# Fourier products moved from before and behind stage 1 into its first three chunks, with x loaded first

**Profile.** One profiled execution on the slowest core, in us unless ns is written; L12 is line 12 of the kernel. 1 busy time (PEld: TensorE's weight loads), 2 busy tenths in 40 slices (PEclk: granted clock), 3 DMA queues, 4 the chain that ended last, 5 costly groups with the idle time before them and its releaser, 6 DMA issues.

```text
span 461.5 us, 14553 instructions
## 1 busy us (share of the span) xinstructions
PE 416.9 (90%) x5610; PEld 277.5 (60%) x5610; DVE 333.7 (72%) x666; ACT 273.4 (59%) x680; POOL 271.3 (59%) x394
## 2 busy tenths in 40 slices
PE   2889999799575699999999999989999999999994
PEld 1745555355342366776667667656777676677653
DVE  7687777784678357787788878876788888765553
ACT  1355555535200356777777777765877877788833
POOL 6015444343400257777677767775778777789933
PEclk9999999999875579999999999998999999999999
DMA  7727779999699919879889898794987986518101
GB/s 221 180 56 218 244 219 265 325 272 280 196 167 201 203 37 162 164 143 159 178 166 165 179 170 142 165 185 102 164 162 165 190 158 125 160 49 274 54 13 46
DMA packets 86088, 77.59 MB, mean 168 GB/s; under 512 B 8835, under 2 KB 82948, under 8 KB 86020
## 3 DMA queue, kind: packets, MB, share of 16 engines
q1 hardware_dynamic: 80164, 70.73, 68.7%
q10 hardware_dynamic: 5856, 5.94, 6.5%
HBM read 54.81 MB, written 21.57 MB: 166 GB/s over the span
## 4 chain that ended last, share of the span: by engine, by line
PE 63%; DVE 4%; DMA 3%; issue 2%; ACT 1%; POOL 0%; POOLq 0%; SPq 0%; ACTq 0%; DVEq 0%
PE psV L816 15%; PE psB L803 15%; PE psA L773 7%; PE psY L896 7%; PE psY L856 7%; PE psA L780 3%; PE psT L863 3%; DMA q_st<-shiftT 3%; DVE nmax L925 2%; PE psX L871 2%; PE psX L846 1%; PE psX L907 1%; PE psA L880 1%; PE psA L791 1%; ACT squares L1083 0%
## 5 line engine op out<-in xcount | busy, mean ns | idle before, releaser
L1099 ACT ACTIVATE prob<-psB 128x512 f32<-128x512 f32 x256 | 139.6, 598 | 68.0 <-PE psB L803 67.5
L925 DVE TENSOR_REDUCE nmax<-psA 128x4 f32<-128x768 f32 x120 | 114.5, 955 | 53.4 <-PE psA L780 53.1
L1186 POOL TENSOR_SCALAR_AFFINE_SELECT prob<-prob 128x512 f32<-128x512 f32 x128 | 81.5, 637 | 85.7 <-ACT prob L1099 85.2
L803 PE MATMUL psB<-q_st,k_st 113*128 113x128 bf16 (+1 forms) x1024 | 82.2, 224 | 4.4 <-DMA q_st<-shiftT 2.9
L816 PE MATMUL psV<-prob,v_st 128*17 128x128 f32 x2048 | 83.9, 279 | 0.9 <-issue 0.9
L1190 POOL TENSOR_SCALAR_AFFINE_SELECT prob<-prob 128x512 f32<-128x512 f32 x128 | 84.4, 659 | 0.0
L803 PEld LDWEIGHTS psB<-q_st,k_st 113*128 113x128 bf16 (+1 forms) x1024 | 59.2, 99 | 32.7 <-issue 25.0
L432 POOL TENSOR_TENSOR part<-left,part 128x1024 bf16<-128x1024 f32 x16 | 34.0, 2128 | 46.7 <-DVE part L361 46.7
L816 PEld LDWEIGHTS psV<-prob,v_st 128*17 128x17 f32 x2048 | 46.7, 97 | 23.4 <-issue 19.9
L773 PE MATMUL psA<-k_st,q_st 49*64 49x192 bf16 x960 | 45.2, 265 | 11.9 <-DVE nmax L925 6.8
L773 PEld LDWEIGHTS psA<-k_st,q_st 49*64 49x64 bf16 x960 | 18.2, 107 | 42.3 <-issue 42.2
(11 more groups left out here) (151 smaller groups left out, 679.6 us busy)
## 6 DMA issues: line engine op xcount, KB each, us to landing
k_st<-k_parts SPq DMA_DIRECT2D x26, 288.0 KB
v_st<-v_rows SPq DMA_DIRECT2D x16, 408.0 KB, 7.5
q_parts<-part SPq DMA_DIRECT2D x16, 384.0 KB, 3.9
k_parts<-part SPq DMA_DIRECT2D x8, 768.0 KB, 4.3
q_st<-q_parts SPq DMA_DIRECT2D x26, 192.0 KB
k_st<-k_parts SPq DMA_DIRECT2D x26, 192.0 KB
v_rows<-vrow SPq DMA_DIRECT2D x8, 544.0 KB, 6.5
xin<-in_L_attn_x SPq DMA_DIRECT2D x33, 128.0 KB, 4.9
```

Source lines behind the costliest of these rows:

```text
L803: op = nc.tensor.matmul(b["psB"][u % 2][:, c:c + P], k_st[0:K_PROB[2 * u // HG], r, 2 * u + hh, (j + t) * P:(j + t + 1) * P], q_st[0:K_PRO ...
L925: nc.vector.tensor_reduce(out=nmax[:, fp, j, :].rearrange("p (a h) -> p a h", a=2)[:, :, 2 * g:2 * g + 2], in_=psum[:, :, 0:2 * AW].rearra ...
L1099: nc.scalar.activation(prob[:, g, 2 * (u % 2):2 * (u % 2) + 2, :, :].rearrange("p h t n -> p (h t n)"), b["psB"][u % 2][:, :], ACT.Exp).th ...
L1186: nc.gpsimd.affine_select(out=prob[:, g, :, 0, :], in_=prob[:, g, :, 0, :], pattern=[[0, 4], [-1, P]], compare_op=ALU.is_ge, fill=0.0, bas ...
```

**Starting point.**

- time, median of 2 runs: 461.82 us
- profiled execution, its own time: 463.23 us
- span of the profile: 461.5 us
- TensorE busy (PE): 416.9 us, 90%
- VectorE busy (DVE): 333.7 us, 72%
- ScalarE busy (ACT): 273.4 us, 59%
- GpSimd busy (POOL): 271.3 us, 59%
- mean granted TensorE clock: 0.955 of full

**Computes.**

```python
x = x + layernorm(attention(layernorm(x), Wq, bq, Wk, bk, Wv, bv, Wo, bo))
x = x + layernorm(real(ifft(fft(layernorm(x)) @ (w_re + 1j * w_im))) + bias)
# attention: softmax(q k^T / 4, allowed where |i - j| <= 64 or i == 0 or j == 0) v, then @ Wo + bo
```

**Patch.** SyncE loads x's first chunk, the identity and Wq and Wk first; the five tables of the Fourier products come behind the biases, Wv and x's second chunk. From then on x is loaded three chunks ahead instead of two. GpSimd raises one value to a power of its own kind ahead of clearing tiles, does chunk 0's power (rstd) before the long clearings, and takes one of VectorE's two clearings of k_st; VectorE does the other behind the first norm. The first Fourier products run in chunk 0 and are copied by ScalarE, the second in chunk 1, and the centring in chunk 2. Waits for the padding and the constants move from before chunk 0 to chunk 3.

```diff
@@ SyncE
         def body(c, par, use, last):
-            if not last:
-                load(c + 2, par)
+            if c + 3 < N1:
+                load(c + 3, 1 - par)
...
-        for name, src in (("wre", "w_re"), ("cosm", "cos_d"), ("nsin", "nsin_d"), ("wim", "w_im"), ("sinm", "sin_d")):
-            fetch(b[name][:, :, :], b[src].rearrange(rows, p=P), "im_in" if name in ("wim", "sinm") else "re_in")
-            if name == "cosm":
-                load(0, 0)
+        load(0, 0)
         fetch(b["ident"][:, :], b["ident_d"], "ident_in")
+        for i, src in enumerate(("Wq", "Wk")):
+            fetch(w_plain[:, i, 0:DC, :], b[src].rearrange(rows, p=P), "weights_in")
...
         load(1, 1)
+        for name, src in (("wre", "w_re"), ("cosm", "cos_d"), ("nsin", "nsin_d"), ("wim", "w_im"), ("sinm", "sin_d")):
+            fetch(b[name][:, :, :], b[src].rearrange(rows, p=P), "tables_in")
...
+        load(2, 0)
@@ VectorE
         def body(c, par, use, last):
             if c == N1 - 3:
                 centre_weights()
+            if c == 2:
+                centre_rows()
             if not (last and par == 1):
                 norm(c + 1, 1 - par, use + par)
+            if c == 2:
+                centre_columns()
...
-        gap(nc.vector, b["k_st"], 0)
-        gap(nc.vector, b["k_st"], 1)
         norm(0, 0, 0)
...
-        for i, dst in enumerate((b["grT"], b["giT"])):
-            dve.wait_ge(s["g_done"], i + 1)
-            for o in range(DC):
-                nc.vector.tensor_copy(dst[:, o, :], psG[i][o][:, 0:D]).then_inc(s["g_copied"], 1)
...
+        gap(nc.vector, b["k_st"], 0)
@@ GpSimd
+        pool.wait_ge(s["half_set"], 1)
+        nc.gpsimd.tensor_tensor(rs1[:, :], b["minus_half"][:, :], b["minus_half"][:, :], ALU.mult).then_inc(s["half_set"], 1)
...
+        pool.wait_ge(s["half_set"], 2)
+        rstd(0)
         gap(nc.gpsimd, b["q_st"], 0)
         gap(nc.gpsimd, b["q_st"], 1)
-        pool.wait_ge(s["half_set"], 1)
-        rstd(0)
+        gap(nc.gpsimd, b["k_st"], 1)
@@ ScalarE
+                if c == 0 and w == 0:
+                    for i, dst in enumerate((b["grT"], b["giT"])):
+                        act.wait_ge(s["g_done"], i + 1)
+                        nc.scalar.copy(dst[:, :, :].rearrange("p c n -> p (c n)"), b["psA"][:, i, :]).then_inc(s["g_copied"], 1)
+                if c == 1 and w == 0:
+                    act.wait_ge(s["m_done"], 1)
+                    nc.scalar.activation(b["mff"][:, :, :].rearrange("p c n -> p (c n)"), b["psA"][:, 0, :], ACT.Identity,
+                                         scale=1.0 / D).then_inc(s["m_set"], 1)
+                if c == EARLY and w == 0:
+                    act.wait_ge(s["pads_out"], 16 * 4)
+                    act.wait_ge(s["consts_in"], 16 * 10)
@@ TensorE
+                if w == 0 and c < 3:
+                    (fourier_first, fourier_second, column_sums)[c]()
+            if c == 0:
+                pe.wait_ge(s["g_copied"], 2)
+            if c == 1:
+                pe.wait_ge(s["m_set"], 1)
+            if c == 2:
+                pe.wait_ge(s["m_set"], 2)
             if not (last and par == 1):
                 turn(c + 1, 1 - par)
...
+        def fourier_first():
+
+            wre, wim, cosm, sinm, nsin = (b[n] for n in ("wre", "wim", "cosm", "sinm", "nsin"))
+            pe.wait_ge(s["tables_in"], 16 * 5)
+            for g, factors in enumerate(((cosm, sinm), (nsin, cosm))):
+                for o in range(DC):
+                    terms = [(w, factor, c) for w, factor in zip((wre, wim), factors) for c in range(DC)]
+                    for n, (w, factor, c) in enumerate(terms):
+                        op = nc.tensor.matmul(b["psA"][:, g, o * D:(o + 1) * D], w[:, c, o * P:(o + 1) * P], factor[:, c, :],
+                                              start=(n == 0), stop=(n == len(terms) - 1))
+                op.then_inc(s["g_done"], 1)
+
+        def fourier_second():
+
+            pe.wait_ge(s["g_copied"], 2)
+            for o in range(DC):
+                terms = [(gT, f, c) for gT, f in ((b["grT"], b["cosm"]), (b["giT"], b["nsin"])) for c in range(DC)]
+                for n, (gT, f, c) in enumerate(terms):
+                    op = nc.tensor.matmul(b["psA"][:, 0, o * D:(o + 1) * D], gT[:, c, o * P:(o + 1) * P], f[:, c, :],
+                                          start=(n == 0), stop=(n == len(terms) - 1))
+            op.then_inc(s["m_done"], 1)
+
+        def column_sums():
+
+            pe.wait_ge(s["ones_set"], 2)
+            pe.wait_ge(s["m_rows"], DC)
+            for c in range(DC):
+                op = nc.tensor.matmul(b["psA"][:, 0, 0:D], b["ones"][:, :], b["mff"][:, c, :], start=(c == 0), stop=(c == DC - 1))
+            op.then_inc(s["m_cols"], 1)
...
-        pe.wait_ge(s["wv_in"], 32)
-        pe.wait_ge(s["g_copied"], 2 * DC)
@@ TensorE, stage 2
-        terms = [(o, i, c) for o in range(DC) for i in range(2) for c in range(DC)]
         for m in range(LEAD):
             for g in range(NG):
                 maxima(0, m, g, (b["psA"], b["psB_both"])[g % 2], 1)
-                if m == 0:
-                    for o, i, c in terms[2 * g:2 * g + 2]:
-                        gT, f = ((b["grT"], b["cosm"]), (b["giT"], b["nsin"]))[i]
-                        mm = nc.tensor.matmul(b["psX"][:, o * D:(o + 1) * D], gT[:, c, o * P:(o + 1) * P], f[:, c, :],
-                                              start=(i + c == 0), stop=(i == 1 and c == DC - 1))
-            if m == 0:
-                mm.then_inc(s["m_done"], 1)
-        pe.wait_ge(s["q0_set"], 2)
-        pe.wait_ge(s["m_rows"], DC)
-        for c in range(DC):
-            op = nc.tensor.matmul(b["psY"][:, 0:D], b["ones"][:, :], b["mff"][:, c, :], start=(c == 0), stop=(c == DC - 1))
-        op.then_inc(s["m_cols"], 1)
```

More of the change, by code:

```diff
@@ L218, in stage1 @@
         "v_done", "part1_done", "left_done", "part2_done", "part3_done", "v_copied", "ones_set", "zeros_set", "gap_set", "half_set", "bias_set", "ordered", "h0_set", "rows_done", "row0_set", "prod_done", "first_sum", "first_set",
-        "gs_copied", "sums_done", "means_done", "centred", "rows_in", "g_done", "g_copied",
-        "ident_in", "re_in", "im_in", "weights_in", "bias_in", "wv_in", "consts_in", "pads_out", "passed")}
+        "gs_copied", "sums_done", "means_done", "centred", "rows_in", "g_done", "g_copied", "m_done", "m_set", "m_rows", "m_cols", "row_sums", "row_means",
+        "ident_in", "tables_in", "weights_in", "bias_in", "wv_in", "consts_in", "pads_out", "passed")}
     x_in = [own.enter_context(nc.semaphore(f"x_in{i}")) for i in range(2)]
@@ L223, in stage1 @@
     psQK = [[b["psB"][0], b["psB"][1]], [b["psX"], b["psY"]]]
-    psG = [[b["psV"], b["psT"]], [b["psX"], b["psY"]]]
     psVV = [b["psB"][0], b["psB"][1], b["psV"], b["psT"]]
@@ L256, in _ @@
     def _(sp):
[L257 to L262, removed]
         def load(c, par):
-            after(sp, "h_done", c - 1)
+            if c >= 2:
+                after(sp, "h_done", c - 1)
             sp.dma_start(xc[:, par, :, :],
@@ L287, in _ @@
         rows = "(c p) n -> p c n"
-        for name, src in (("wre", "w_re"), ("cosm", "cos_d"), ("nsin", "nsin_d"), ("wim", "w_im"), ("sinm", "sin_d")):
-            fetch(b[name][:, :, :], b[src].rearrange(rows, p=P), "im_in" if name in ("wim", "sinm") else "re_in")
-            if name == "cosm":
-                load(0, 0)
+        load(0, 0)
         fetch(b["ident"][:, :], b["ident_d"], "ident_in")
+        for i, src in enumerate(("Wq", "Wk")):
+            fetch(w_plain[:, i, 0:DC, :], b[src].rearrange(rows, p=P), "weights_in")
+        for w in range(4):
+            sp.sem_inc(qk_out[w], OUTS[w % 2])
+        for w in range(2):
+            sp.sem_inc(v_out[w], 16)
+        for name, n in CREDIT.items():
+            sp.sem_inc(s[name], n)
         for i, name in enumerate(("bq", "bk")):
@@ L296, in _ @@
                              allow_slow_non_contiguous=True).then_inc(s["bias_in"], 16)
-        for i, src in enumerate(("Wq", "Wk")):
-            fetch(w_plain[:, i, 0:DC, :], b[src].rearrange(rows, p=P), "weights_in")
+        for i, src in enumerate(("bq", "bk")):
+            fetch(w_plain[:, i, DC, :], b[src].rearrange("(a n) -> a n", a=1).broadcast_to([P, D]), "rows_in")
         fetch(b["wv"][:, :, 0:D], b["Wv"].rearrange(rows, p=P), "wv_in")
         fetch(b["bv_all"][:, :], b["bv"].rearrange("(a n) -> a n", a=1).broadcast_to([P, D]), "wv_in")
-        for i, src in enumerate(("bq", "bk")):
-            fetch(w_plain[:, i, DC, :], b[src].rearrange("(a n) -> a n", a=1).broadcast_to([P, D]), "rows_in")
         load(1, 1)
+        for name, src in (("wre", "w_re"), ("cosm", "cos_d"), ("nsin", "nsin_d"), ("wim", "w_im"), ("sinm", "sin_d")):
+            fetch(b[name][:, :, :], b[src].rearrange(rows, p=P), "tables_in")
         fetch(b["wo"][:, :, :], b["Wo"].rearrange(rows, p=P), "consts_in")
@@ L310, in _ @@
```

(63 more changed lines are left out.)

**After the run.** The edit cost 2.9% of the run time.

The changed kernel takes 474.71 us (median of 11 runs, 471.15 to 480.57) beside 461.76 us for the kernel before (median of 10 runs, 457.57 to 466.22). The ratio is 1.0294, 95% interval 1.0247 to 1.0341. The profiled execution took 480.57 us (span 478.8), the longest of the eleven.

A forecast was written before the change was run, and what follows sets the result against it. The prediction took most of stage 1 to be bound by TensorE, so work added there counts in full. About 3 us lost in stage 1 less 2.5 regained in the hand-over gave 462.3 us, range 458.5 to 466.0.

The forecast's parts named there:

- Chunk 0 can begin its Q product at an estimated 14.5 instead of 22.7 us: Start of stage 1: x arrives sooner, so chunk 0's Q product can begin at 14.5 instead of 22.7 us.
- Chunk 1 starts near 34 us: Stage 1: after chunk 0 with the first Fourier products, chunk 1 starts near 34 instead of 36.3 us, 2 us gained.
- the 6.9 of the products: Chunk 0: thirty-two first Fourier products at 1.03 us for four, overlapping to about 6.9 us in all.
- The tables: Loads for chunk 0's Fourier products: behind 2.2 MB, at 222 GB/s, 3.5 MB are in by about 17 to 18 us.
- Chunks 1 and 2 pay 5.9 us: Stage 1: sixteen products in chunk 1 (3.4 us), column sums (0.9) and waiting (1.6) in chunk 2 give back 5.9 us.
- The wait for VectorE's centring: Chunk 2: centring on VectorE around a norm that already ends just when TensorE wants it, about 1.6 us of waiting.
- The earlier load of x saves 1.2 us: Stage 1: loading x earlier may save the 1.2 us that VectorE waits for a chunk at 88 us.
- Stage 1 ends about 3 us later: End of stage 1: with its gains and additions taken together, it comes about 3 us later.
- The 2 to 3 us of the hand-over: Hand-over: shifts issued about 4.3 us sooner, but their transfer stands in full queues, so 2 to 3 us counted as gained.

**Why the prediction was wrong.**

**The main cause.** VectorE's first operation on hc, the normalised rows of chunk 0, a tensor_scalar that usually takes 0.4 us, stood for 12.18 us, from 7.9 us until GpSimd's last long clearing had ended. Below this is called the stop. The change had put those clearings behind GpSimd's first power, so that they began 0.08 us ahead of the operation. In the kernel before, GpSimd's clearings ran from 1.61 to 8.62 us and VectorE's operations on hc from 16.74 us, so the two never met. With the clearings alone put off until VectorE had passed, the kernel took 462.9 us (ratio to the kernel before 1.0004, interval 0.9946 to 1.0062), where the changed one has the ratio 1.0294: within that interval, the whole measured loss. Chunk 7 of stage 1 then starts 12.4 us sooner than in the changed kernel. With the clearings in place and only the form of chunk 0's four operations changed, to scalar_tensor_tensor, they took 1.67 us, and the kernel 465.3 us in its one run.

The Trainium skill's page "SBUF — State Buffer", section "Who interferes with whom", has the rule: VectorE and GpSimd share one pair of ports, held exclusively for a whole instruction by whichever begins first, and tensor_scalar is among the operations that can want both ports, while a two-input operation contends only with a GpSimd operation that reads. By that rule the traces agree on which forms stood. With the clearings put off, the tensor_scalars that met the last of them took 1.49 and 1.40 us for 0.20 and 0.17, while VectorE's tensor_tensors, tensor_reduces and memset kept their times beside the clearings, which read nothing. With the other form for hc, scalar_tensor_tensor took 1.67 us for four, and the bias's tensor_scalar was recorded as 10.36 us for 0.17. Two tensor_tensors there were recorded as 3.88 and 2.94 us for 0.42, but they stood behind VectorE's own clearing and ended with it, so they say nothing on the rule. On one point the measurement goes beyond it: hc stood over three GpSimd instructions in a row, and not over one. No run here shows the ports themselves.

**The step that failed.** "Chunk 0 can begin its Q product at an estimated 14.5 instead of 22.7 us." The sum put nothing down for what GpSimd, whose work the change reorders, would now run beside VectorE. Measured: 28.30 us, and 16.30 with the clearings put off. The 1.8 us that are left of the miss lie behind hc, in TensorE's start. From the first turning to the Q product it took 6.79 us (9.51 to 16.30) where it had taken 4.50 (18.22 to 22.72): its first eight turnings took 1.94 us instead of 1.06, and its next four products 2.04 instead of 1.10. No Fourier products went ahead of them any more; with the Fourier products moved and x loaded as before, the same stretch took 7.11 us.

**Chunk 1 starts near 34 us.** Measured 47.40; 35.01 without the stop. The length of chunk 0 holds once hc is free: 18.7 us for the 19.5 forecast, a usual 11.6 and the 6.9 of the products. The tables were late all the same. They were forecast for 17 to 18 us, and with the clearings put off the last landed at about 19.8 us. That cost next to nothing (the first product ran 3.51 us behind the Q product's start, where the next product usually runs 3.43 behind it) only because the Q product was late too.

**Chunks 1 and 2 pay 5.9 us, for the second Fourier products, the column sums and a wait for VectorE's centring.** Measured 3.4 in chunk 1 and 1.8 in chunk 2, in sum 5.2 to 5.3. The wait for VectorE's centring was 0.5 us, and the prediction had counted 1.6.

**The earlier load of x saves 1.2 us.** Right: chunk 5 lasts 13.25 us instead of 14.50, and VectorE's wait of 1.17 us for x is gone from it.

**Stage 1 ends about 3 us later.** Measured 15.1 us later, by chunk 7's start. Without the stop it was 2.7 us later. So the terms of stage 1 were mostly right, and one that was missing was larger than all of them. That the time without the stop came to 462.9 us, beside the 462.3 forecast, is in part luck. The 2 to 3 us of the hand-over weren't there: the shifts (made from the score maxima, and needed by the queries before the main loop) landed 3.6 us later than before, 158.99 for 155.35. The rest of the span, from that landing on, was 2.6 us shorter, 303.5 for 306.1, which no term had. About 1.7 us of it, by an estimate, are a stretch of 3.4 us at half the clock (granted 0.50, 313.7 to 317.1 us) in the profile of the kernel before; the cause of the rest is open.

**2 to 3 us come back in the hand-over.** They don't. The shifts are issued 4 us sooner after the start of chunk 7 (29.7 instead of 33.8 us), which the prediction had at 4.3, but they land 46.4 to 47.8 us after it in all six kernels profiled (the one before, the changed one and four variants). With the second products and the centring put back into stage 2 alone, the shifts are issued at 33.7 us and land at 47.4, no later than the 47.8 of the changed kernel. Issued sooner, the transfer takes longer: 16.1 to 17.5 us in the four kernels that issue at 29.6 to 29.7 us, and 12.0 and 13.1 in the two that issue at 33.7 to 33.8. The queues are full while it stands (share 1.11 from 132 to 156 us before; 1.05 and 1.12 from 144 to 168 us in the changed kernel). SyncE issues the frames ahead of it at the same point in both, from 17.1 and 17.2 us after chunk 7's start on, which would explain the fixed landing; no run moved them, so this isn't shown.

**What the move itself costs.** With the Fourier products moved and nothing else changed, the kernel took 474.66 us beside 464.3 (ratio 1.0277, 1.0131 to 1.0422); chunk 7 starts 13.5 us late. They had stood where TensorE waited for x, and where TensorE waited for VectorE and the queues; between 48 and 60 us TensorE is busy for 12.00 of 12 us. The early start of x was to pay for that: put beside the move alone, chunk 7 comes 10.8 us sooner with x first and the clearings out of the way. The stop then cost 12.4 us, more than all of it.

**What to carry to other kernels.**

When work is reordered on GpSimd, look at which operations of VectorE will run beside it: a long clearing that begins just ahead of a tensor_scalar can hold it for as long as the clearings last, here 12 us for an operation of 0.4. Put long clearings where VectorE has nothing of that form on the path, or use another form for the operation. Small products are cheap where TensorE waits anyway and cost their full length where it is full, and a transfer that stands in a full queue isn't worth issuing sooner: here 4 us at the issue moved the landing by nothing.

**What was not expected of the hardware.**

- The stop went on across three GpSimd instructions in a row (two of q_st, one of k_st, 12.1 us): the tensor_scalar on hc was not let through between them, or not so that it could end. With hc written by scalar_tensor_tensor, even a tensor_scalar of 2 elements in each partition is recorded as 10.36 us long, to 19.96 us, and GpSimd's last clearing ends at 19.93. Yet the next operation in VectorE's order, its own clearing, is recorded at its usual 5.18 us from 14.78 us on, where GpSimd's second clearing ends. So the engine was not stopped over all three there; why, is open.
- The first products of TensorE take twice their usual time after it has stood idle from the start (1.94 us for eight turnings, 1.06 once it had worked), though the granted clock of the windows reads 1.00 there. In these profiles that column can't be used for TensorE's first products; the durations can. With the Fourier products moved and nothing else changed, this cost 2.6 us ahead of chunk 0.
